# Layer 0 up-projections of the query and key latents issued as pairs on 64 rows each

## What was changed

In layer 0 the key projection and the first rope part of the query (cosine side) become one piece: two matmuls of 64 contraction rows each, rows 64 to 127 into bank A and rows 0 to 63 into bank B. In the same way the value projection goes to bank A together with the second rope part of the query (sine side) in bank B. The query projection also uses 64 rows, alone. The piece a_rope_q is gone; its two reads by VectorE follow the key sum and precede the value read. All other pieces stand where they stood. In slot 0 the value step comes before the split of the key. Weights and results are the same.

```diff
--- before.py
+++ after.py
@@ -66,7 +66,7 @@
         {4: "w_split", 24: "w_ternary", 29: "w_turn"},),
     prepare=(
         {2: "a_stats", 5: "a_norm", 8: "a_turn", 9: "a_latent", 11: "a_rope_k", 12: "a_key",
-         13: "a_split_k a_value", 15: "a_rope_q a_query", 19: "a_split_q", 21: "a_norms", 24: "a_peak",
+         13: "a_split_k a_value", 15: "a_query", 19: "a_split_q", 21: "a_norms", 24: "a_peak",
          27: "a_flag", 31: "a_shift"},
         {1: "a_stats", 5: "a_norm", 7: "a_turn", 8: "a_qkv", 10: "a_square a_rms", 13: "a_rope a_gain",
          20: "a_transpose a_split_k", 21: "a_split_q", 31: "a_shift"}),
@@ -80,14 +80,14 @@
         {4: "x", 5: "x", 8: "x", 12: "x", 18: "x", 24: "x", 25: "x", 30: "x_last"}))
 
 SPECIAL = {
-    0: {0: "a_stats a_norm a_turn a_latent a_rope_k a_key a_rope_q a_split_k a_query a_split_q a_value a_norms a_peak "
+    0: {0: "a_stats a_norm a_turn a_latent a_rope_k a_key a_value a_split_k a_query a_split_q a_norms a_peak "
            "a_flag a_shift"},
     1: {0: "a_stats", 1: "a_norm a_turn", 4: "w_split", 8: "a_latent a_rope_k a_key", 9: "a_split_k a_value",
-        12: "a_rope_q", 14: "a_query", 24: "w_ternary", 25: "a_split_q", 27: "a_norms", 29: "w_turn a_peak",
+         14: "a_query", 24: "w_ternary", 25: "a_split_q", 27: "a_norms", 29: "w_turn a_peak",
         31: "a_flag a_shift"},
     2: {0: "f_out01 f_out23", 1: "a_stats f_turn", 2: "f_project", 3: "f_stats", 4: "f_norm", 5: "a_norm",
         9: "a_turn a_latent a_rope_k", 11: "a_key", 13: "a_split_k", 14: "a_value", 17: "f_split",
-        19: "a_rope_q a_query", 23: "a_split_q f_logits", 24: "f_scores", 25: "a_norms", 27: "a_peak",
+        19: "a_query", 23: "a_split_q f_logits", 24: "f_scores", 25: "a_norms", 27: "a_peak",
         28: "f_choose0", 30: "a_flag", 31: "a_shift f_choose1 f_choose2 f_gates"},
     BATCH: {0: "x", 2: "f_out01", 3: "a_stats", 4: "f_out23", 5: "a_norm f_turn", 6: "f_project f_stats",
         7: "a_turn a_qkv", 8: "f_norm x", 9: "f_split", 13: "a_square a_rms a_rope", 14: "f_logits", 16: "x",
@@ -110,7 +110,7 @@
     2 * BATCH + 2: {}}
 
 USES = dict(f_out01="AB", f_out23="AB", f_turn="A", f_project="B", f_split="A", f_logits="B", f_gates="B", x="AB", a_turn="B",
-            a_latent="A", a_rope_k="AB", a_key="A", a_value="B", a_rope_q="AB", a_query="A", a_norms="AB", a_peak="A", a_qkv="AB",
+            a_latent="A", a_rope_k="AB", a_key="AB", a_value="AB", a_query="A", a_norms="AB", a_peak="A", a_qkv="AB",
             a_transpose="AB", w_turn="A")
 
 
@@ -123,7 +123,7 @@
 
 OB, AB, BB, YB = 4, 5, 6, 7
 LAST_BANKS = (YB, 0, 1, 2, 3, OB, AB)
-SPARE = dict(a_key={AB: 0}, a_value={BB: 1}, a_rope_q={AB: 2, BB: 3}, a_query={AB: OB})
+SPARE = dict(a_key={AB: 0, BB: 1}, a_value={AB: 2, BB: 3}, a_query={AB: OB})
 
 
 HEAD_C, F_C, A_C, O_C = (0, 80), (80, 84), (84, 88), (88, 92)
@@ -633,15 +633,13 @@
                                                    rs[:, 3, lo + b:lo + b + 1], ALU.mult, ALU.add)
                         last.then_inc(sems[name], 1)
 
-                    def rope_parts(i, name, cols):
-
-                        dve.wait_ge(a_full, use("A", i, name))
-                        V.scalar_tensor_tensor(ropeA[:, 0:SEQ], ps[:, home(i, name, AB), :], bcol[:, cols[0]:cols[0] + 1], cosT[:],
-                                               ALU.add, ALU.mult).then_inc(a_read, 1)
-                        dve.wait_ge(b_full, use("B", i, name))
-                        V.scalar_tensor_tensor(ropeB[:, 0:SEQ], ps[:, home(i, name, BB), :], bcol[:, cols[1]:cols[1] + 1], sinT[:],
-                                               ALU.add, ALU.mult).then_inc(b_read, 1)
-                        dve.wait_ge(b_read, use("B", i, name))
+                    def rope_part(i, name, rope, col, table, bank):
+
+                        full, read, c = ((a_full, a_read, "A"), (b_full, b_read, "B"))[bank == BB]
+                        dve.wait_ge(full, use(c, i, name))
+                        V.scalar_tensor_tensor(rope[:, 0:SEQ], ps[:, home(i, name, bank), :], bcol[:, col:col + 1], table[:],
+                                               ALU.add, ALU.mult).then_inc(read, 1)
+                        dve.wait_ge(read, use(c, i, name))
 
                     def rope_sum(i, name, col, dst, made):
                         dve.wait_ge(a_full, use("A", i, name))
@@ -652,11 +650,11 @@
                         dve.wait_ge(sems[made], at(made, i))
 
                     def values0(i):
-                        dve.wait_ge(b_full, use("B", i, "a_value"))
+                        dve.wait_ge(a_full, use("A", i, "a_value"))
                         to = vals[part(i, "prepare")][:, :, 0:HEADS * VH].rearrange("p t (h d) -> p t h d", d=VH)
-                        V.tensor_tensor(to[:, :, :, 0:HD], ps[:, home(i, "a_value", BB), :].rearrange("p (t h d) -> p t h d", t=NT, d=HD),
+                        V.tensor_tensor(to[:, :, :, 0:HD], ps[:, home(i, "a_value", AB), :].rearrange("p (t h d) -> p t h d", t=NT, d=HD),
                                         bv_row[:].rearrange("p (h d) -> p h d", d=HD)[:, None, :, :]
-                                        .to_broadcast([P, NT, HEADS, HD]), ALU.add).then_inc(b_read, 1)
+                                        .to_broadcast([P, NT, HEADS, HD]), ALU.add).then_inc(a_read, 1)
 
                     n1 = NT * 20
 
@@ -985,15 +983,16 @@
                                     dve.wait_ge(a_full, use("A", i, "w_turn"))
                                     V.tensor_copy(tern[:], ps[:, AB, 0:5 * 64]).then_inc(a_read, 1)
                                 elif name == "a_rope_k":
-                                    rope_parts(i, name, (2, 3))
+                                    rope_part(i, name, ropeA, 2, cosT, AB)
+                                    rope_part(i, name, ropeB, 3, sinT, BB)
                                 elif name == "a_key":
                                     rope_sum(i, name, 1, kf, "key_made")
+                                    rope_part(i, name, ropeA, 5, cosT, BB)
                                 elif name == "a_value":
                                     if numbers[i] == 0:
                                         dve.wait_ge(vals_made, 1)
+                                    rope_part(i, name, ropeB, 6, sinT, BB)
                                     values0(i)
-                                elif name == "a_rope_q":
-                                    rope_parts(i, name, (5, 6))
                                 elif name == "a_query":
                                     rope_sum(i, name, 4, qf, "query_made")
                                 elif name == "a_square":
@@ -1273,23 +1272,24 @@
                                     mm(ps[:, AB, :], w_k[:, 0, :], xnT[:], start=True, stop=True).then_inc(a_full, 1)
                                     mm(ps[:, BB, :], w_k[:, 1, :], xnT[:], start=True, stop=True).then_inc(b_full, 1)
                                 elif name == "a_key":
-                                    free(i, name)
-                                    mm(ps[:, home(i, name, AB), :], w_ckv[:, 0, :], ctT[:], start=True, stop=True).then_inc(a_full, 1)
-                                elif name == "a_value":
-                                    free(i, name)
-                                    for b in range(NT):
-                                        last = mm(ps[:, home(i, name, BB), b * P:(b + 1) * P], tile(ctT, b), w_ckv[:, 1, :],
-                                                  start=True, stop=True)
-                                    last.then_inc(b_full, 1)
-                                elif name == "a_rope_q":
                                     if numbers[i] == 0:
                                         pe.wait_ge(second_loaded, 16)
                                     free(i, name)
-                                    mm(ps[:, home(i, name, AB), :], w_q[:, 1, :], ctT[:], start=True, stop=True).then_inc(a_full, 1)
-                                    mm(ps[:, home(i, name, BB), :], w_q[:, 2, :], ctT[:], start=True, stop=True).then_inc(b_full, 1)
+                                    mm(ps[:, home(i, name, AB), :], w_ckv[64:P, 0, :], ctT[64:P, :], start=True, stop=True)\
+                                        .then_inc(a_full, 1)
+                                    mm(ps[:, home(i, name, BB), :], w_q[0:64, 1, :], ctT[0:64, :], start=True, stop=True)\
+                                        .then_inc(b_full, 1)
+                                elif name == "a_value":
+                                    free(i, name)
+                                    mm(ps[:, home(i, name, BB), :], w_q[0:64, 2, :], ctT[0:64, :], start=True, stop=True)\
+                                        .then_inc(b_full, 1)
+                                    for b in range(NT):
+                                        last = mm(ps[:, home(i, name, AB), b * P:(b + 1) * P], ctT[64:P, b * P:(b + 1) * P],
```

(4 more changed lines are left out.)

## The program it belongs to

```python
# layer 0 attention, x: (8, 512, 128), layernormed before it
ct_q = x @ Wd_q_w + Wd_q_b                       # 128 -> 64
qt_c = heads(ct_q @ Wu_q_w + Wu_q_b)             # 64 -> 128
qt_r = heads(_rope(ct_q @ Wq_r_w + Wq_r_b, cos, sin))
query = qt_c + qt_r
ct_kv = x @ Wd_kv_w + Wd_kv_b                    # 128 -> 64
kt_c = heads(ct_kv @ Wu_k_w + Wu_k_b)            # 64 -> 128
kt_r = heads(_rope(x @ Wk_r_w + Wk_r_b, cos, sin))
key = kt_c + kt_r
value = heads(ct_kv @ Wu_v_w + Wu_v_b)
attn = softmax(query @ key^T / scale)
out = (attn @ value) @ Wo_w + Wo_b
# then x + out, a layer 0 expert block (8 experts, top 2, 2 shared),
# a causal layer 1 attention and a layer 1 expert block (6 experts, top 2, 1 shared)
```

## Baseline

| | |
|---|---|
| median of 3 runs | 1022.67 us (1019.36 to 1023.46) |
| the profiled execution | 1019.74 us, span 1017.8 us, granted clock 0.971 |
| TensorE matmuls busy | 884.5 us (87%) |
| VectorE busy | 698.1 us (69%) |
| ScalarE busy | 566.7 us (56%) |
| GpSimd busy | 159.3 us (16%) |

### One profiled run, no edit

The page is one execution under the profiler, slowest core; times in us unless marked ns, Lnnn a source line. Parts: engine busy times, 40 slices in busy tenths (PEclk is TensorE's granted clock), DMA queues, the critical chain, the costliest instruction groups (busy, mean ns, idle before and its releaser), DMA issues. The chain is left out here.

```text
span 1017.8 us, 18136 instructions
## 1 busy us (share of the span) xinstructions
PE 884.5 (87%) x6643; PEld 432.7 (43%) x6651; DVE 698.1 (69%) x2088; ACT 566.7 (56%) x833; POOL 159.3 (16%) x132
## 2 busy tenths in 40 slices
PE   7587889999899998998888988888888889899965
PEld 2122234434334353343454544545454545354543
DVE  4765476676665766658657677677878696867576
ACT  1475866566665765657646345365656555454511
POOL 1100001203112031120211201120212111112110
PEclk8699999999999999999999979999999999999999
DMA  6220222221222122212040501204050504031200
GB/s 238 68 62 22 65 102 83 75 65 38 95 63 78 55 67 94 58 38 83 16 162 1 177 2 57 101 8 150 2 157 1 157 1 124 34 87 60 74 1 23
DMA packets 51735, 72.36 MB, mean 71 GB/s; under 512 B 3284, under 2 KB 49148, under 8 KB 49340
## 3 DMA queue, kind: packets, MB, share of 16 engines
q1 hardware_dynamic: 51356, 69.71, 21.3%
q10 hardware_dynamic: 288, 1.45, 0.4%
HBM read 53.90 MB, written 17.26 MB: 70 GB/s over the span
## 5 line engine op out<-in xcount | busy, mean ns | idle before, releaser
L482 ACT ACTIVATE prob<-ps 128x1024 f32<-128x1024 f32 (+3 forms) x512 | 422.0, 863 | 228.1 <-PE ps L1076 114.8
L1091 PE MATMUL ps<-prob,vals 128*32 128x512 f32 (+3 forms) x2048 | 236.7, 534 | 7.8 <-DVE o_sb L793 6.5
L893 DVE SCALAR_TENSOR_TENSOR work<-work,ps 128x512 f32<-128x512 f32 x136 | 93.4, 687 | 99.2 <-ACT work L537 98.4
L1070 PE MATMUL ps<-q_st,k_st 32*128 32x512 f16 (+3 forms) x1024 | 120.6, 349 | 36.8 <-ACT prob L482 29.1
L537 ACT ACTIVATE work<-ps 128x512 f32<-128x512 f32 x136 | 81.3, 597 | 125.2 <-PE ps L1214 123.5
L1235 PEld LDWEIGHTS ps<-down,work 128*128 128x128 f32 x1088 | 141.3, 194 | 19.2 <-issue 3.0
L1235 PE MATMUL ps<-down,work 128*128 128x128 f32 x1088 | 144.5, 278 | 0.9 <-POOL work L450 0.9
L1212 PE MATMUL ps<-f_hi,up_hi 128*128 128x512 f16 x272 | 105.9, 389 | 21.3 <-DVE x_mix L824 10.4
L450 POOL TENSOR_TENSOR work<-work 128x512 f32<-128x512 f32 x56 | 74.0, 1321 | 313.7 <-DVE work L899 296.4
L1070 PEld LDWEIGHTS ps<-q_st,k_st 32*128 32x128 f16 x1024 | 33.9, 91 | 186.9 <-ACT prob L482 124.6
L450 POOL TENSOR_TENSOR work<-work,gate_cols 128x512 f32<-128x512 f32 x50 | 65.4, 1308 | 265.8 <-DVE work L899 265.8
(11 more groups left out here) (178 smaller groups left out, 934.5 us busy)
## 6 DMA issues: line engine op xcount, KB each, us to landing
k_st<-k_rows SPq DMA_DIRECT2D x16, 512.0 KB, 4.0
q_st<-q_rows SPq DMA_DIRECT2D x16, 512.0 KB, 3.9
work<-g_rows SPq DMA_DIRECT2D x4, 2048.0 KB, 7.7
gate_cols<-g_rows SPq DMA_DIRECT2D x4, 2048.0 KB, 7.6
work<-g_rows SPq DMA_DIRECT2D x4, 1536.0 KB, 6.6
gate_cols<-g_rows SPq DMA_DIRECT2D x3, 1536.0 KB, 6.6
k_rows<-khi SPq DMA_DIRECT2D x32, 128.0 KB, 2.4
q_rows<-qhi SPq DMA_DIRECT2D x32, 128.0 KB, 3.3
```

Of the source, the lines that this page charges most:

```text
L482: A(prob[:, j % 3, 2 * half:2 * half + 2, q0:SEQ], ps[:, 2 * half:2 * half + 2, q0:SEQ], ACT.Exp, scale=SCORE_SCALE[layer]).then_inc(sems[ ...
L893: V.scalar_tensor_tensor(u[:, k % 2, :], th[:, k % 2, :], 1.0, ps[:, AB, :], ALU.add, ALU.mult).then_inc(a_read, 1)
L1070: last = mm(ps[:, hh, q0:SEQ], k_st[head, own, g, kb * P:(kb + 1) * P], q_st[head, own, g, q0:SEQ], start=True, stop=not layer)
L1091: last = mm(ps[32 * hh:32 * hh + 32, OB, q0:SEQ], vh, prob[:, j % 3, hh, q0:SEQ], start=kb == 0, stop=kb == NT - 1)
```

## Forecast, written ahead of the run

TensorE was taken to set the pace in slots 3 to 7: 0.65 + 1.5 + 1.5 - 2.0 = +1.7 us per batch, +8.3 us for five; slot 2 gains 2, slots 0 and 1 add 0.5: about +7, 1029.5 us (1021 to 1037).

## Timing with the edit

The kernel now needs 1.6% more time.

| | before | after |
|---|---|---|
| median | 1021.01 us (1016.65 to 1023.46, 4 runs) | 1035.84 us (1030.64 to 1038.0, 4 runs) |
| ratio after / before | | 1.0155, 95% interval 1.0122 to 1.0188 |
| profiled execution, span | 1019.74 us, 1017.8 us | 1030.64 us, 1028.7 us |
| granted clock over the span | 0.971 | 0.968 |
| TensorE busy | 884.5 us | 871.2 us |

The changed kernel is slower by 14.8 us in the medians. Not all of the 13.3 us is work saved: 8.7 us of it lie in layer 1 (slots 8 to 14), where both kernels issue the same instructions and only the granted clock differs.

A forecast was written before the change was run, and what follows sets the result against it.

The forecast's parts named there:

- Pairs overlap, 2.0 us saved per batch: Layer 0 projections: two 64-row products on different row groups overlap, one microsecond estimated per pair, 2.0 us saved per batch.
- The waits, 0.65 + 1.5 + 1.5 us: Slots 3 to 7: added TensorE waits for both banks, 0.65 us at key, 1.5 at value, 1.5 at f_xn transpose.
- Without overlap, near 1046 us: Rival for the whole kernel: the pairs don't overlap at all, time near 1046 us; no separate chance given.
- Waits aren't made up later: Steady layer 0 rounds, slots 3 to 7: TensorE sets the pace, so a stall there isn't made up later; no separate size.
- Slot 2 gains 2 us: Slot 2, layer 0: its pieces stand apart, so it gains 2 us.
- Slots 0 and 1 add about 0.5 us: Slots 0 and 1, layer 0: together they add about 0.5 us to the time.

## Afterwards

### Why the prediction was right in direction and mechanism, and where its sum fell short

The forecast was 1029.5 us, about 7 us slower; measured was 14.8 us slower, 1035.84 against 1021.01 us. The time lies in the forecast range, 1021 to 1037 us, near its upper end, and that it does so owes something to the width of the range: the change itself was twice what the sum gave. (The forecast was built on 1022.67 us, the median of three runs; with a fourth the kernel before stands at 1021.01 us.) (Below, a slot is the stretch of the pipeline in which TensorE does the attention of one batch element while the next element's projections are made.)

**The main cause** is that pairing puts each projection behind reads by VectorE that it didn't need before, since a pair takes both of the two PSUM banks that the pieces share. TensorE idles 1.16 us ahead of the key pair, 1.49 us ahead of the value pair and 1.59 us ahead of the transpose of f_xn, the next piece in one of the two banks, against 0.28 us ahead of the key and 0.45 us ahead of the query before: 3.5 us more, for 1.9 us of work saved (four products of 4.0 us together became two pairs of 1.05 and 1.1 us). With TensorE kept busy in those gaps by matmuls that nobody reads, the slot took 66.67 us, against 64.74 us before: 1.9 us is the loss by waits, net of the gain (the listed waits explain 1.6 us of it, gaps too short to be listed the rest). With the overlap undone and the order, banks and waits of the change kept, the slot took 66.85 us: inside these slots the overlap of both pairs, 1.7 us of TensorE's busy time, is worth 0.2 us. The rest of it only turns into waiting for VectorE. On top of this, the granted clock fell behind the waits in three of the five slots, 1.3 us each.

**Pairs overlap, 2.0 us saved per batch: right, the size slightly high.** The measured saving is 1.9 us. Two fp32 products of 64 rows x 512 columns take 1.05 us together, and 2.0 us on 128 rows. The prediction had taken that from eight passes on four column groups; row groups behave alike. The Trainium skill, "TensorEngine Tiling (Array Packing)", section "PSUM Bottleneck", says of such packing that it speeds up TensorE but not the emptying of PSUM; the trace agrees: VectorE's reads kept their 0.75 us each, and the waits are for them.

**The waits, 0.65 + 1.5 + 1.5 us: right, the first a little small.** Measured are 0.88 us more ahead of the key, 1.49 and 1.59 us. The first was reckoned to the end of the second rope read (357.64 us in the changed kernel); TensorE started 0.15 us after it. Sum and saving: +1.7 us per batch forecast, +1.9 us measured with the gaps filled, which kept the clock up, and 2.2 us in slot 3 and 2.0 us in slot 7 of the changed kernel, where it stayed up by itself.

**Without overlap, near 1046 us: wrong.** This rival lies 16 us above the forecast, which is 2.0 us for each of eight batches, with waits as long as before. With every product of a pair on 128 rows again the kernel took 1026.39 us, 7.5 us above the kernel before in medians and not 23: the waits shrank from 1.49 to 0.66 us and from 1.59 to 0.94 us as the products grew. Saving and wait are not independent terms here, since VectorE's reads set when the next piece can start.

**Waits aren't made up later: right.** With the read of the value put first, the wait ahead of the transpose fell by 0.69 us, and slots with the same clock were 0.7 us shorter.

**The clock: missing from the sum.** In slots 4 to 6 the two long waits on end let TensorE's granted clock fall to its lower level for some 3.4 us behind them. The attention round there took 1.94 instead of 1.07 us, and each slot 1.3 us more, 3.9 us in all. With the waits filled by matmuls that nobody reads, the clock stayed at 1.00 and the 1.3 us went away. The waits don't do it every time: in slot 3 of the changed kernel the same wait of 1.59 us stands ahead of the transpose, and the round after it ran at full clock, as TensorE's timeline shows:

```profile
161.55 0.63 PE L1110 MATMUL ps<-first,f_xn 128*128 128x128 f32 x4 [1.59 <-DVE vals L655]
...
162.43 1.07 PE L1090 MATMUL ps<-prob,vals 128*32 128x512 f32 x8
```

The Trainium skill, "TensorE: Matmul & The Clock Gate", section "A second HAM failure mode: psum-queue depth-cycling", tells of a kernel in which short idle times between groups of matmuls, while PSUM banks are cycled, let the clock swing between its two levels; the trace agrees, with a granted clock of 0.50 at 365 to 367 us behind waits of 1.49 and 1.59 us.

**Slot 2 gains 2 us: right.** There the key stands two half-rounds behind the first ropes, the value three behind the key, the transpose three behind the value. TensorE's timeline of the changed kernel in that slot has no wait at these places:

```profile
106.75 0.69 PE L1278 MATMUL ps<-ctT,first 64*128 64x512 f32 x1
...
110.61 0.69 PE L1284 MATMUL ps<-ctT,second 64*128 64x512 f32 x1
...
114.62 0.66 PE L1110 MATMUL ps<-first,f_xn 128*128 128x128 f32 x4
```

and of the kernel before:

```profile
114.12 1.13 PE L1288 MATMUL ps<-ctT,second 128*128 128x512 f32 x2
115.09 1.02 PE L1289 MATMUL ps<-ctT,second 128*128 128x512 f32 x2
```

The rope rows at 114.12 and 115.09 us, 2.0 us together, are gone, their work hidden beside key and value, and the slot went from 49.32 to 47.45 us. With the products on 128 rows again, and all else as changed, this slot took 48.98 us: 1.5 of the 1.9 us are the overlap. The same pairs gain 1.9 us where VectorE has time to empty the banks, and lose 1.9 us where it hasn't.

**Slots 0 and 1 add about 0.5 us: too small, by how much stays open.** In these two profiles they add 2.6 us. In slot 1 the key pair waits 1.02 us and the value pair 1.49 us; only part of it was made up where the rope piece had been, and the attention round that began at 64.29 us began at 65.36 us. The other 1.5 us came later in the slot, where the granted clock was 0.50 instead of 0.75 from 75 to 80 us and 0.54 instead of 1.00 from 80 to 85 us. Whether the change caused that longer fall was not settled; it stands in a stretch without changed pieces. Slot 1 is 1.7 to 2.5 us longer than before in all four profiled kernels that have the new waits (61.33 to 62.12 against 59.64 us), but the start-up ahead of it varies more than that between executions: with the same code in slots 0 to 2, the kernel with the gaps filled in slots 3 to 7 took 24.73 us for slot 0, and the changed kernel 27.47 us.

The terms as measured add up: slots 3 to 7 at full clock 2.2 + 3 x 1.9 + 2.0 = 9.9 us, the clock in slots 4 to 6 3.9 us, slot 2 -1.9 us, slots 0 and 1 +2.6 us, together 14.5 us against the lag of 14.6 us at the end of slot 7. That this is close to the 14.8 us of the medians is partly chance. The profiled execution was the fastest of the four of the changed kernel (1030.64 us, granted clock 0.968; the others 1034.85 to 1038.0 us, 0.960 and 0.961), and by its end the lag was 10.9 us. The other three lost more, at a lower clock; no trace shows where.

What stays open: where the clock falls in layer 1 differs between profiled executions of kernels that run the same code there (0.89 before and 1.00 after in one slot, 64.03 against 61.49 us). Each kernel was profiled once, so whether the change shifts these falls, or chance does, can't be told.

### What to carry to other kernels

Packing two products side by side on TensorE nearly halved their time here (1.05 against 2.0 us), but it also ties their result banks together: each pair waits for the later of two banks, and what follows waits for both reads. Before counting the saved microseconds, lay the reads that empty the banks in order and see whether the engine that does them is ready by then; where it isn't, the packed work turns into waiting. The pairs were a gain only where the pieces stood apart (1.9 us in slot 2); reading first the bank that the next piece needs took 0.7 us off a slot, and still left it 1.3 us longer than before the change. Count waits of TensorE that follow each other closely as possibly dearer than their length: here two of about 1.5 us cost 1.3 us more, by the clock, in three of five slots.

### What the runs showed of the hardware that was not expected

- Behind waits of 1.49 and 1.59 us, with 1.2 us of matmuls between them, TensorE's granted clock fell to the lower level for some 3.4 us in three of five slots. Behind waits of 1.48 and 0.90 us it fell in two of five, behind waits of 0.66 and 0.94 us in none.
- 2.6 us of matmuls that nobody reads, added to a slot in which the clock had fallen, made it 1.3 us shorter; added to a slot in which it had not, they left its length the same (66.95 against 66.96 us).
- An fp32 product on 64 rows that runs alone takes as long as one on 128 rows: the two passes of the query take 1.12 us either way. Only side by side do half the rows save time.
